# A two-layer selective-scan network on one core: reversed arrays dropped from the first layer's features, their transposes moved to ScalarE, and one product by C moved from GpSimd to VectorE

## The diff under test

Three things. The features write only directions 0 and 1 of U; the turn is done by ScalarE into two alternating buffers, and GpSimd does nothing there. In the scan, a unit of direction 2 or 3 loads the matching block of direction 0 or 1, and TensorE (two products) and GpSimd (du) read it backwards. And in the first layer's scan the product by C of state 8 for the third channel tile moves from GpSimd into VectorE's instruction, which then covers three tiles. In the second layer's scan the instructions stay the same.

```diff
-        col, row_rev, col_rev = sb("col", [128, L]), sb("row_rev", [128, L]), sb("col_rev", [128, L])
+        col = [sb(f"col{q}", [128, L]) for q in range(2)]
...
             def image(b):
                 for t in range(ND0):
-                    for k, src, ready, count in (
-                            (0, row[t], row_ready[t], (b + 1) * NCHUNK), (1, col, col_ready, tile(b, t) + 1),
-                            (2, row_rev, rev_ready, tile(b, t) + 1), (3, col_rev, col_rev_ready, tile(b, t) + 1)):
-                        sp.wait_ge(ready, count)
-                        done = stored[t] if k == 0 else stored[ND0 - 1 + k]
-                        sp.dma_start(Uv[b, k, t], src[:, :].rearrange("p (c j) -> p c j", j=T)).then_inc(done, 16)
+                    n = tile(b, t)
+                    sp.wait_ge(row_ready[t], (b + 1) * NCHUNK)
+                    sp.dma_start(Uv[b, 0, t], row[t][:, :].rearrange("p (c j) -> p c j", j=T)).then_inc(stored[t], 16)
+                    sp.wait_ge(col_ready, n + 1)
+                    sp.dma_start(Uv[b, 1, t], col[n % 2][:, :].rearrange("p (c j) -> p c j", j=T)).then_inc(col_stored[n % 2], 16)
...
+            def turn(b, t):
+
+                n = tile(b, t)
+                act.wait_ge(row_ready[t], (b + 1) * NCHUNK)
+                wait(act, col_stored[n % 2], n // 2 * 16)
+                act.activation(col[n % 2][:, :].rearrange("p (w h) -> p w h", h=H),
+                               row[t][:, :].rearrange("p (h w) -> p w h", w=W), ACT.Copy).then_inc(col_ready, 1)
...
+                if b > 0:
+                    turn(b - 1, 2)
                 take_conv(b, 0)
                 take_conv(b, 1)
                 take_own(b, 0)
+                turn(b, 0)
                 for c in range(2, 5):
                     take_conv(b, c)
                 if not is_last(b):
                     scale(b + 1)
                 for c in range(5, NCHUNK):
                     take_conv(b, c)
+                turn(b, 1)
...
-            def turn(b, t):
-
-                n = tile(b, t)
-                dve.wait_ge(row_ready[t], (b + 1) * NCHUNK)
-                wait(dve, stored[ND0], n * 16)
-                wait(dve, col_rev_ready, n)
-                dve.tensor_copy(col[:, :].rearrange("p (w h) -> p w h", h=H),
-                                row[t][:, :].rearrange("p (h w) -> p w h", w=W)).then_inc(col_ready, 1)
-
             def image(b):
                 conv(b, 0)
-                if b > 0:
-                    turn(b - 1, 2)
                 if not is_last(b):
                     measure(b + 1)
-                turn(b, 0)
-                if not is_last(b):
                     normalise(b + 1)
                 conv(b, 2)
-                turn(b, 1)
 
             measure(0)
             normalise(0)
             over_batches(dve, image)
-            turn(B - 1, 2)
-
-        @block.gpsimd
-        def _(pool):
-            def image(b):
-                for t in range(ND0):
-                    n = tile(b, t)
-                    pool.wait_ge(row_ready[t], (b + 1) * NCHUNK)
-                    wait(pool, stored[ND0 + 1], n * 16)
-
-                    pool.sem_inc(passed, 1)
-                    pool.tensor_copy(row_rev[:, :], row[t][:, ::-1]).then_inc(rev_ready, 1)
-                    pool.wait_ge(col_ready, n + 1)
-                    wait(pool, stored[ND0 + 2], n * 16)
-                    pool.sem_inc(passed, 1)
-                    pool.tensor_copy(col_rev[:, :], col[:, ::-1]).then_inc(col_rev_ready, 1)
-
-            over_batches(pool, image)
...
-    SHARE = tuple(range(NS)) if nd > 1 else (0, 2, 4, 6)
+    C_STATES = tuple(range(NS)) if nd > 1 else (0, 2, 4, 6)
+    SHARE = tuple(s for s in C_STATES if nd == 1 or s != 8)
...
+        def in_order(g, tile):
+
+            return tile[..., ::-1] if folds(g) else tile
...
-                eng.dma_start(u[q][:, :, :], U[n]).then_inc(loaded[q], 16)
+                eng.dma_start(u[q][:, :, :], U[partner(g) if folds(g) else n]).then_inc(loaded[q], 16)
...
-                wait(eng, hcp_ready, (n - 1) * ROWS_IN)
+                if n >= 2:
+                    last = C_STATES[(n - 2) % C_PARTS * ROWS_IN + ROWS_IN - 1]
+                    wait(eng, hcp_ready, pool_products((n - 2) // C_PARTS, last))
...
-                    last = pe.matmul(prep_ps[0:XROWS + rank], wx[q][:, t, :], u[q][:, t, :],
+                    last = pe.matmul(prep_ps[0:XROWS + rank], wx[q][:, t, :], in_order(g, u[q][:, t, :]),
                                      start=t == 0, stop=t == nd - 1)
...
-                    last = pe.matmul(y_ps[:, t, :], D_ident[q][:, t, :], u[q][:, t, :], start=True, stop=False)
+                    last = pe.matmul(y_ps[:, t, :], D_ident[q][:, t, :], in_order(g, u[q][:, t, :]), start=True, stop=False)
...
-                part = m // ROWS_IN
+                row = C_STATES.index(s)
+                part = g * C_PARTS + row // ROWS_IN
                 pool.wait_ge(scanned, (g * NS + s + 1) * J)
                 pool.wait_ge(c_in[part % 2], (part // 2 + 1) * 16)
                 wait(pool, summed_pool, m - 3)
                 pool.tensor_tensor(hc_pool[:, m % 4, :], h[:, s % (2 * GROUP), J - 1, :],
-                                   c_sb[:, part % 2, m % ROWS_IN, :], ALU.mult).then_inc(hcp_ready, 1)
+                                   c_sb[:, part % 2, row % ROWS_IN, :], ALU.mult).then_inc(hcp_ready, 1)
...
-                pool.tensor_tensor(du[q][:, :, :], delta[q][:, :, :], u[q][:, :, :], ALU.mult).then_inc(du_ready, 1)
+                pool.tensor_tensor(du[q][:, :, :], delta[q][:, :, :], in_order(g, u[q][:, :, :]), ALU.mult).then_inc(du_ready, 1)
```

More of the change, by code:

```diff
@@ L124, in layer0_features @@
         row_ready = [sem(f"row_ready{t}") for t in range(ND0)]
-        col_ready, rev_ready, col_rev_ready = sem("col_ready"), sem("rev_ready"), sem("col_rev_ready")
-        stored = [sem(f"stored{k}") for k in range(ND0 + K0 - 1)]
+        col_ready = sem("col_ready")
+        stored = [sem(f"stored{t}") for t in range(ND0)]
+        col_stored = [sem(f"col_stored{q}") for q in range(2)]
         block = ctx.enter_context(nc.Block())
@@ L160, in _ @@
                 sp.wait_ge(stored[t], 16 * B)
-            for k in range(1, K0):
-                sp.wait_ge(stored[ND0 - 1 + k], 16 * B * ND0)
+            for q in range(2):
+                sp.wait_ge(col_stored[q], 16 * B * ND0 // 2)
         @block.tensor
@@ L232, in take_conv @@
                     wait(act, col_ready, n - 2)
-                    wait(act, rev_ready, n - 2)
                 act.wait_ge(conv_done, m + 1)
@@ L268, in _ @@
             take_own(B - 1, 2)
+            turn(B - 1, 2)
         @block.vector
@@ L301, in conv @@
                 wait(dve, col_ready, n - 2)
-                wait(dve, rev_ready, n - 2)
                 acc = row[t][:, :].rearrange("p (h w) -> p h w", w=W)
@@ L378, in scan_phase @@
     B_RING = 2 if nd > 1 else 4
-    C_PARTS = NSH // ROWS_IN
-    C_STEP = ng * (SHARE[1] - SHARE[0])
+    C_PARTS = len(C_STATES) // ROWS_IN
+    C_STEP = ng * (C_STATES[1] - C_STATES[0])
     on_pe = (dict(xproj=0, dt=(3, 4, 5), mid=8, low=10) if nd > 1 else
```

## The computation

```python
h = silu(depthwise3x3(in_proj(group_norm(x))) + conv_b)          # 384 channels
xr = h.reshape(B, Din, L); xt = swapaxes(h, 2, 3).reshape(B, Din, L)
xs = stack([xr, xt, xr[..., ::-1], xt[..., ::-1]], axis=1)       # K = 4 directions
x_dbl = einsum('bkdl,kcd->bkcl', xs, x_proj_weight)              # dts_r (12), Bs (16), Cs (16)
delta = softplus(dts_r @ dt_projs_weight + bias)
hstate = exp(delta * A) * hstate + (delta * u) * Bs              # over l, 16 states
ys = sum_n(hstate * Cs) + Ds * u
y = ys[:, 0] + ys[:, 2, :, ::-1]; yt = ys[:, 1] + ys[:, 3, :, ::-1]
x = x + out_proj(layer_norm(y + yt turned back))
```

## The kernel as it stood

| | us |
|---|---|
| median of 3 runs (29147.71 to 29154.94) | 29153.88 |
| the profiled execution | 29158.4 |
| its span in the trace | 29156.3 |
| TensorE busy | 23982.2 (82%) |
| VectorE busy | 26059.6 (89%) |
| ScalarE busy | 15890.5 (55%) |
| GpSimd busy | 24985.2 (86%) |
| features of the first layer, about | 0 to 1020 |
| its scan, about | 1020 to 20880 |
| one product on TensorE with the backward operand (L618, mean) | 0.592 |

### One profiled run, no edit

The page is one execution under the profiler, slowest core; times in us unless marked ns, Lnnn a source line. Parts: engine busy times, 40 slices in busy tenths (PEclk is TensorE's granted clock), DMA queues, the critical chain, the costliest instruction groups (busy, mean ns, idle before and its releaser), DMA issues. The chain is left out here.

```text
span 29156.3 us, 221262 instructions
## 1 busy us (share of the span) xinstructions
PE 23982.2 (82%) x57234; PEld 9113.3 (31%) x57234; DVE 26059.6 (89%) x22445; ACT 15890.5 (55%) x25991; POOL 24985.2 (86%) x11064
## 2 busy tenths in 40 slices
PE   8778777877877787787788778778789988888888
PEld 3223322322332332232233233223334433333332
DVE  8899999999999999999999999999841159999996
ACT  2455555555555555555555555555422256666663
POOL 1699999999999999999999999999600059999995
PEclk9999999999999999999999999999999999999999
DMA  6433333333333333333333333333442257777778
GB/s 205 180 134 143 139 134 137 143 135 136 143 137 134 139 143 133 138 143 134 134 141 141 133 141 143 132 136 141 176 133 78 78 176 230 230 230 230 230 230 291
DMA packets 1193905, 4581.44 MB, mean 157 GB/s; under 512 B 254096, under 2 KB 292000, under 8 KB 827296
## 3 DMA queue, kind: packets, MB, share of 16 engines
q1 hardware_dynamic: 1093392, 4218.08, 40.7%
q10 hardware_dynamic: 99248, 349.22, 3.4%
HBM read 3908.20 MB, written 658.64 MB: 157 GB/s over the span
## 5 line engine op out<-in xcount | busy, mean ns | idle before, releaser
L904 DVE TENSOR_TENSOR_SCAN s_h<-s_dA,s_state,s_dbu 128x512 f32<-128x512 f32 x15296 | 18543.7, 1261 | 257.7 <-ACT s_dA L766 243.3
L842 POOL TENSOR_TENSOR s_dbu<-s_du,s_b_sb 128x1536 f32<-128x1536 f32 (+1 forms) x5634 | 17837.2, 3172 | 4.4 <-DVE s_h L904 3.0
L766 ACT ACTIVATE s_dA<-s_delta,s_negA 128x512 f32<-128x512 f32 x15360 | 10437.0, 687 | 8343.9 <-DVE s_h L904 8335.3
L638 PE MATMUL s_y_ps<-s_hc,s_ident 128*128 128x512 f32 x20992 | 10078.0, 599 | 1.5 <-DVE s_hc L914 1.5
L914 DVE TENSOR_TENSOR s_hc<-s_h,s_c_ps 128x1024 f32<-128x1024 f32 (+1 forms) x5632 | 6300.1, 1119 | 414.9 <-issue 383.2
L851 POOL TENSOR_TENSOR s_hc_pool<-s_h,s_c_sb 128x512 f32<-128x512 f32 x4864 | 6345.9, 1305 | 202.1 <-DVE s_h L904 197.5
L628 PE MATMUL s_c_ps<-s_bc,s_sel 96*128 96x512 bf16 x6400 | 2360.3, 388 | 3807.9 <-DVE s_hc L914 3807.1
L646 PE MATMUL s_y_ps<-s_hc_pool,s_ident 128*128 128x512 f32 x9728 | 5025.0, 598 | 0.0
L638 PEld LDWEIGHTS s_y_ps<-s_hc,s_ident 128*128 128x128 f32 x20992 | 4055.7, 193 | 3012.1 <-issue 2785.4
L859 POOL TENSOR_TENSOR s_du<-s_delta,s_u 128x1536 f32<-128x1536 f32 (+1 forms) x450 | 1139.7, 2533 | 2802.4 <-ACT s_delta L753 2758.0
L628 PEld LDWEIGHTS s_c_ps<-s_bc,s_sel 96*128 96x128 bf16 x6400 | 573.0, 97 | 7420.9 <-DVE s_hc L914 6282.1
(11 more groups left out here) (157 smaller groups left out, 13194.2 us busy)
## 6 DMA issues: line engine op xcount, KB each, us to landing
s_b_sb<-rows SPq DMA_DIRECT2D x1794, 1024.0 KB, 5.4
s_c_sb<-rows SPq DMA_DIRECT2D x1216, 1024.0 KB, 6.7
s_u<-U SPq DMA_DIRECT2D x257, 768.0 KB
Y<-s_yo ACTq DMA_DIRECT2D x256, 768.0 KB, 8.4
s_prev<-Y SPq DMA_DIRECT2D x128, 768.0 KB, 6.1
s_u<-U SPq DMA_DIRECT2D x193, 256.0 KB
U<-f_row SPq DMA_DIRECT2D x24, 2048.0 KB, 17.3
U<-f_col SPq DMA_DIRECT2D x24, 2048.0 KB, 7.1
```

The source lines that it names most:

```text
L638: last = pe.matmul(y_ps[:, t, :], ident[:, :], hc[:, s % 2, j, :], start=False, stop=nd > 1 and s == NS - 1)
L766: act.activation(dA[:, n % DECAYS, :], delta[g % 2][:, t, :], ACT.Exp, scale=negA[g % 2][:, a:a + 1]).then_inc(dA_ready, 1)
L842: pool.tensor_tensor(dbu[:, s % AHEAD, :, :], a, b, ALU.mult).then_inc(dbu_ready, 1)
L904: dve.tensor_tensor_scan(h[:, s % (2 * GROUP), j, :], dA[:, (n * J + j) % DECAYS, :], dbu[:, s % AHEAD, j, :], initial, ALU.mult, ALU.add) ...
```

## On the chip

Change in run time: -1.2%.

After the change the kernel took 28792.22 us (median of 4 runs, 28784.33 to 28794.21) against 29152.89 for the kernel before: a ratio of 0.9876, 95% interval 0.9859 to 0.9893, 361 us less.

A forecast was written before the change was run, and what follows sets the result against it. GpSimd was taken to bound the first layer's scan: 0.95 us saved in each of 256 units, 243 us, plus about 15 us in the features, gave 28,895 us, between 28,820 and 29,030.

The forecast's parts named there:

- This step of the prediction: First layer's scan: GpSimd, busy all of the time, sets the pace; moving state 8's product takes 1.2 us a unit off it.
- The way in which the prediction had GpSimd hold VectorE: Scan: VectorE's 1.5 us idle before its product by C is TensorE awaiting loads issued behind GpSimd's products.
- The forecast's way to the slower side: Scan: if the 1.5 us wait is independent of GpSimd, VectorE needs 77.7 us a unit, about 29,250 us; slower 0.07.
- The first step that failed: Scan: with GpSimd and VectorE level, a little is lost between them: 76.3 to 76.4 us a unit, 0.95 saved.
- The second step that failed: Features: VectorE loses three 3.7 us turns an image, but the loop over TensorE holds none; about 15 us with the tail.
- The tail: End of the features: dropping GpSimd's last reversals and their stores shortens it; about 15 us for the features in all.

## Afterwards

### Why the kernel gained more than was predicted

**The main cause: one product less on the engine that sets the pace.** Of the 361 us, some 300 come from a single GpSimd instruction of each of the 256 units, the product by C that went to VectorE. With that move alone the kernel took 28855.6 us, 301 less than before; with all of the change but the move, 29094.3, 62 less. Before, GpSimd was busy for all of the scan, 77.34 us a unit. The product, 1.26 us by its record, was worth 1.16 us a unit, and 1.16 x 256 = 298 us. This step of the prediction, which bound the scan by GpSimd and not by VectorE although VectorE showed hardly any wait for it (5.4 us in 7000), was right.

**The way in which the prediction had GpSimd hold VectorE was right too.** The prediction read 1.5 us a unit of unexplained idle time before VectorE's product as TensorE waiting for a load that SyncE issues only behind GpSimd's progress. With that load issued earlier and GpSimd's work unchanged, the time stayed at 29157.2 us against 29156.4, and VectorE waited 149 us in 7000 for GpSimd's input products where it had waited 135 without a named releaser. The forecast's way to the slower side, that this wait is a cost apart from GpSimd, thereby falls.

**The first step that failed: the loss between two level engines.** The prediction summed GpSimd to 76.1 us a unit and VectorE to 75.25 of work and 0.9 of waits, 76.2, and then added 0.1 to 0.2 us "lost between them", a term for which it named no row, which left 0.95 us saved. Measured: 76.18, with no such loss; the sum of the rows was the answer. The 0.21 us x 256 = 54 us are about half of the error. The program lets GpSimd be up to four input products ahead of VectorE, which may be why nothing was lost; no run varied that number. That the two engines are indeed level shows with a second product moved: VectorE then sets the pace at 76.70 us a unit (75.70 of work and 1.0 of waits for decays), GpSimd waits 1.4 us a unit, and the kernel takes 28927.2 us, 135 more. One product was what there was room for.

**The second step that failed: the features, 15 us predicted, 67 measured.** The prediction held that the loop of the images runs over TensorE and holds no turn, so that taking three turns of 3.7 us an image off VectorE wins little. That was right: with the turns back on VectorE the kernel takes 28786.5 us against 28792.2. What it left out is what GpSimd's copies did to VectorE. The trace of the kernel before shows it, VectorE's steps first and GpSimd's copies behind them:

```profile
59.90 36.13 DVE L311 SCALAR_TENSOR_TENSOR f_row<-f_pad,f_taps,f_row 128x4096 f32<-128x4096 f32 x8
...
422.50 42.56 DVE L311 SCALAR_TENSOR_TENSOR f_row<-f_pad,f_taps,f_row 128x4096 f32<-128x4096 f32 x8
...
497.42 39.35 DVE L311 SCALAR_TENSOR_TENSOR f_row<-f_pad,f_taps,f_row 128x4096 f32<-128x4096 f32 x8
```

```profile
420.39 5.53 POOL L353 COPY f_col_rev<-f_col 128x4096 f32<-128x4096 f32 x1 [26.16 <-DVE f_col L320]
433.00 5.18 POOL L349 COPY f_row_rev<-f_row 128x4096 f32<-128x4096 f32 x1 [7.07 <-DMA U<-f_row_rev]
...
510.54 3.86 POOL L349 COPY f_row_rev<-f_row 128x4096 f32<-128x4096 f32 x1 [19.89 <-ACT f_row L235]
```

Eight equal steps took 42.56 us with two copies beside them and 39.35 with one, where the first image, before any copy, needed 36.13: 3.2 us for each copy. The instruction's own record (ns, minimum, median, maximum) in the kernel before and after:

```profile
L311 DVE SCALAR_TENSOR_TENSOR f_row<-f_pad,f_taps,f_row x128: 4483/4485/7787, 59.9 to 1004.5; 128x4096 f32<-128x4096 f32 x128
```

```profile
L322 DVE SCALAR_TENSOR_TENSOR f_row<-f_pad,f_taps,f_row x128: 4483/4485/4486, 60.6 to 938.8; 128x4096 f32<-128x4096 f32 x128
```

The median step takes 4.485 us, but one that meets a GpSimd copy is held for up to 3.3 us more. In the tile on the loop that was 3.2 us an image. From the first of tile 2's steps of this kind in image 0 to the same in image 6 the kernel before took 724.8 us and the kernel after 695.5, 29 less; 6 x 3.2 = 19 of them are these collisions. Some 7 more are copies that met VectorE between the group means and the normalised image, on the same loop:

```profile
243.69 3.58 DVE L72 TENSOR_TENSOR f_sq<-f_gm 96x2 f32<-96x2 f32 x1
...
368.22 6.73 DVE L291 TENSOR_SCALAR f_xin<-f_xin,f_gm,f_rstd 96x4096 f32<-96x4096 f32 x2 [1.99 <-ACT f_rstd L83]
```

These two take 0.16 and 4.73 us where no copy runs beside them. From that point of image 6 to VectorE's last convolution step it is another 37 us: before, VectorE's stretch held three turns (11 us), 7 us of waiting for a buffer still being stored, and six collisions (19 us). Not all of these 37 were needed, as in the kernel after TensorE's last chunk comes behind VectorE's last step: with the turns back on VectorE its last step ended 16 us later, and the scan started no later. With GpSimd's copies kept, but nothing read or stored from them, the kernel takes 28838.6 us, 46 more than the kernel after, and the scan starts 50 later. So the copies make up most of the 67 us; how the other 17 or so divide, between fewer stores, the turns and the copies' other places, stays open.

The Trainium skill, in the page "SBUF — State Buffer", section "Who interferes with whom", says that a VectorE instruction with two SBUF inputs contends with a GpSimd instruction that reads SBUF, and that one with at most one SBUF input does not, unless it runs in a 2-port mode, which takes the port pair that the two engines share. This case's traces agree: the convolution step reads `pad` and `row` from SBUF and lost 3.2 us to a copy of 3.6, while in the scan, where VectorE takes one operand of each scan and product from PSUM, GpSimd's product of three tiles keeps 3.43 us and the scan 1.26 to 1.27 although VectorE is busy for 98.7% of the time and GpSimd for all of it. One large SBUF input is no guarantee: the normalisation above has one and took up to 6.73 us in place of 4.73, and with the copies kept a convolution's first step, which reads only `pad`, took 5.69 us in place of 2.35 beside a copy. No view shows in which mode an instruction ran.

**The tail was mis-sized the other way.** The prediction gave about 15 us to the features as a whole, mostly for the last reversals and their stores at their end. From VectorE's last convolution step to the scan's first du it was 69.9 us before and 68.4 after: in place of GpSimd's reversals (3.6 us each) stand two ScalarE turns of 7.1 us and a tile that waits for them.

### What to carry to other kernels

Where an engine shows no idle time at all, suspect that its work sets the pace even if hardly any other engine is shown waiting for it: its delay may travel through a queue whose program order ties a load to its progress, and issuing that load earlier tells the two apart. When work moves between two engines that are nearly level, take the larger of the two sums, waits included, and do not add a loss that no row shows; here there was none. And before costing the removal of an engine's side work, compare the longest with the median duration of the other engine's same instruction: here 7.8 against 4.5 us stood for time that no list of waits shows.

### What the hardware showed that was not expected

- One GpSimd copy of 128x4096 (3.60 us alone) that meets a VectorE step with two SBUF operands costs VectorE 3.2 to 3.3 us, and its own record is stretched to between 3.7 and 7.8 us. Steps with one large SBUF input were held too, by up to 3.3 us.
- The same transpose, a read of 4096 floats in steps of 64, took ScalarE 7.1 to 7.5 us and VectorE 3.6 to 3.8. ScalarE's softplus of 128x1536 took 1.48 us, which scaled to 4096 would be 4 us, an estimate.
- Operands read backwards cost nothing that shows: 592 ns for a TensorE product of 512 columns, 3.42 us for GpSimd's du, with either order, and 77.37 against 77.34 us a unit of the scan with and without backward reads.
